# Four transformer layers on one core: transposed scores and one-hot matmuls of the cross attention issued in rounds of four row groups, with both pairs of banks taken together

## What was changed

Each round takes both pairs of banks first. Then come the score matmuls of groups 0 to 3, then the one-hot matmuls of groups 0 to 3; each pair is signalled after its second one-hot matmul. The number of matmuls and their operands are the same.

```diff
                     for r in range(HG + 1):
                         if r < HG:
-                            for p in range(2):
-                                key = ("R", l, b, "cs", r, p)
-                                pair = take(*key)
-                                for u in range(2):
-                                    g = 2 * p + u
-                                    pe.matmul(pair[0:LC, u * N:(u + 1) * N], kblk[group(g), r * LC:(r + 1) * LC],
-                                              qT[group(g), :], start=True, stop=False)
-                                for u in range(2):
-                                    g = 2 * p + u
-                                    mm = pe.matmul(pair[0:LC, u * N:(u + 1) * N], neghot[group(g), r * P:r * P + LC],
-                                                   mT4[group(g), :], start=False, stop=True)
-                                mm.then_inc(*filled(*key))
+                            at = [take("R", l, b, "cs", r, p) for p in range(2)]
+                            for g in range(G):
+                                pe.matmul(at[g // 2][0:LC, g % 2 * N:(g % 2 + 1) * N],
+                                          kblk[group(g), r * LC:(r + 1) * LC], qT[group(g), :], start=True, stop=False)
+                            for g in range(G):
+                                mm = pe.matmul(at[g // 2][0:LC, g % 2 * N:(g % 2 + 1) * N],
+                                               neghot[group(g), r * P:r * P + LC], mT4[group(g), :],
+                                               start=False, stop=True)
+                                if g % 2 == 1:
+                                    mm.then_inc(*filled("R", l, b, "cs", r, g // 2))
```

## The computation

```python
x = _L0_xcond_ref(x, ...); x = _L1_xcond_ref(x, ...)
x = _L2_xcond_ref(x, ...); x = _L3_xcond_ref(x, ...)
# cross attention of layer 0: B = 4, N = 512, S = 77, NH = 16 heads of hd = 8
q_c = _ln(x) @ W_qc + b_qc
k_c, v_c = jnp.split(_ln(context) @ W_kvc + b_kvc, 2, axis=-1)
...
c_attn_w = jax.nn.softmax(jnp.einsum('bhqd,bhsd->bhqs', q_c, k_c) * scale, axis=-1)
c_attn_out = jnp.einsum('bhqs,bhsd->bhqd', c_attn_w, v_c)
```

## Where the time went without the edit

| | before |
|---|---|
| time, median of 3 (lowest to highest) | 2078.92 us (2076.02 to 2080.08) |
| profiled execution: its time, its span | 2066.63 us, 2064.5 us |
| TensorE matmul busy (PE) | 1703.0 us, 82% |
| VectorE busy (DVE) | 1210.9 us, 59% |
| ScalarE busy (ACT) | 810.0 us, 39% |
| mean granted clock of TensorE | 0.808 |
| chain that ended last | PE 60%, DVE 21%, ACT 9%, issue 6% |

### Profiler output for the unedited kernel

One profiled execution on the slowest core, in us unless ns is written; L12 is line 12 of the kernel. 1 busy time (PEld: TensorE's weight loads), 2 busy tenths in 40 slices (PEclk: granted clock), 3 DMA queues, 4 the chain that ended last, 5 costly groups with the idle time before them and its releaser, 6 DMA issues.

```text
span 2064.5 us, 26891 instructions
## 1 busy us (share of the span) xinstructions
PE 1703.0 (82%) x9750; PEld 723.7 (35%) x9750; DVE 1210.9 (59%) x4073; ACT 810.0 (39%) x994; POOL 295.0 (14%) x373
## 2 busy tenths in 40 slices
PE   3877988878879778878887889798989898998976
PEld 1312233424444444434433232333333332424243
DVE  4887766415164476585678866676756565663141
ACT  0053545551313223222245354454535444455512
POOL 1001110202020211210111201121201202101010
PEclk8587989888875677675687688898989899899976
DMA  5101100000000000100100101001010101000000
GB/s 194 45 4 48 36 13 2 2 1 8 1 25 1 0 1 1 47 0 1 31 19 1 48 29 37 12 19 30 13 36 1 48 1 48 1 1 9 5 6 5
DMA packets 23370, 42.99 MB, mean 21 GB/s; under 512 B 5883, under 2 KB 16187, under 8 KB 22856
## 3 DMA queue, kind: packets, MB, share of 16 engines
q1 hardware_dynamic: 22664, 36.17, 6.6%
q10 hardware_dynamic: 576, 5.11, 0.6%
HBM read 30.18 MB, written 11.08 MB: 20 GB/s over the span
## 4 chain that ended last, share of the span: by engine, by line
PE 60%; DVE 21%; ACT 9%; issue 6%; POOL 1%; DMA 1%; SPq 1%; ACTq 0%; DVEq 0%; POOLq 0%
PE ps L796 7%; DVE mx L1500 5%; PE ps L814 4%; PE ps L778 4%; PE ps L691 4%; PE ps L869 3%; PE ps L961 3%; PE ps L783 3%; PE ps L882 3%; PE ps L950 3%; ACT ptc L1092 3%; PE ps L873 3%; PE ps L846 2%; PE ps L731 2%; PE ps L628 2%
## 5 line engine op out<-in xcount | busy, mean ns | idle before, releaser
L1034 ACT ACTIVATE pt<-ps 128x1024 f32<-128x1024 f32 x384 | 389.5, 1025 | 473.9 <-PE ps L778 283.2
L1500 DVE TENSOR_REDUCE mx<-ps 128x1 f32<-128x512 f32 x512 | 323.3, 684 | 92.2 <-PE ps L691 91.2
L691 PE MATMUL ps<-kstack,qstack 48*128 48x512 bf16 x768 | 222.1, 446 | 64.7 <-DVE mx L1500 27.2
L796 PE MATMUL ps<-pt,vs 128*16 128x512 f32 x1536 | 222.3, 653 | 0.4 <-ACT pt L1034 0.4
L1497 DVE CUSTOM_DVE_ANT_0 ps<-ps,smask 128x512 f32<-128x512 f32 x256 | 171.4, 716 | 69.8 <-PE ps L691 69.4
L778 PE MATMUL ps<-qstack,kstack 51*128 51x512 bf16 x768 | 171.0, 419 | 28.9 <-ACT gact L1113 7.5
L691 PEld LDWEIGHTS ps<-kstack,qstack 48*128 48x128 bf16 x768 | 49.3, 96 | 285.2 <-issue 135.0
L1566 DVE RECIPROCAL mrden<-ps 128x16 f32<-128x16 f32 x64 | 16.4, 256 | 196.5 <-PE ps L814 196.2
L1522 DVE TENSOR_REDUCE cmx<-ps 128x8 f32<-128x616 f32 x96 | 76.3, 797 | 71.6 <-PE ps L852 36.8
L1614 DVE MAX8 top<-late 128x8 f32<-128x77 f32 x256 | 42.2, 229 | 108.2 <-ACT late L993 108.2
L1092 ACT ACTIVATE ptc<-ps,kbias 77x1024 f32<-77x1024 f32 x64 | 67.9, 1107 | 84.1 <-PE ps L882 74.3
(11 more groups left out here) (221 smaller groups left out, 2678.6 us busy)
## 6 DMA issues: line engine op xcount, KB each, us to landing
qk_parts<-split SPq DMA_DIRECT2D x72, 128.0 KB, 2.4
qstack<-qk_parts SPq DMA_DIRECT2D x48, 96.0 KB
kstack<-qk_parts SPq DMA_DIRECT2D x48, 96.0 KB
qstack<-qk_parts SPq DMA_DIRECT2D x48, 64.0 KB
kstack<-qk_parts SPq DMA_DIRECT2D x48, 64.0 KB
w<-in_w ACTq DMA_DIRECT2D x1, 1856.0 KB, 11.6
w<-in_w ACTq DMA_DIRECT2D x1, 1728.0 KB, 17.2
qstack<-qk_parts SPq DMA_DIRECT2D x48, 32.0 KB
```

The source lines that it names most:

```text
L691: pe.matmul(take(*key)[:, :], qstack[r:r + STACK_Q, j * N + t * P:j * N + (t + 1) * P], kstack[r:r + STACK_Q, j * N:(j + 1) * N], start=Tr ...
L796: mm = pe.matmul(ob[o_r:o_r + VS, :], vs[:, (kt * H + hh) * VS:(kt * H + hh + 1) * VS], pt[:, o_p:o_p + N], start=kt == 0, stop=kt == TT - 1)
L1034: act.activation(pt[:, o_p:o_p + 2 * N], bank_of(*key)[:, :], ACT.Exp, scale=SCALE)\
L1500: dve.tensor_reduce(m1, bank[:, :], AX_X, ALU.max).then_inc(*emptied(*key))
```

## Expected

TensorE was taken as the seldom idle engine, working in program order. Round 0 delays of 10 x 1.15 = 11.5 us, a third absorbed, gave about +8 us: 2086 us, slower by 0.35%, range 2073 to 2094 us.

## On the chip

Change in run time: +0.75%.

| | before | after |
|---|---|---|
| median (lowest to highest), 6 executions each | 2076.51 us (2061.54 to 2080.08) | 2089.64 us (2087.56 to 2094.99) |
| ratio, 95% interval | | 1.0075 [1.0043, 1.0107] |
| profiled execution: its time, its span | 2066.63 us, 2064.5 us | 2087.67 us, 2085.5 us |
| mean granted clock | 0.808 | 0.806 |

The kernel is slower by 13.1 us, or 0.75%.

A forecast was written before the change was run, and what follows sets the result against it.

The forecast's parts named there:

- Four row groups already run at once, so the new order wins nothing: Score and one-hot matmuls of a round: already follow each other in 1.90 us where both pairs are free; little left to win.
- The strongest way to the other side: Half of 48 rounds lose 0.6 us each to queued second-pair matmuls, none afterwards: -14 against +8, 2072 us; chance of faster 0.17.
- TensorE takes its work in program order: TensorE around the change: the seldom idle engine, said to run its work in program order; no size given.
- In round 0 the first exponent starts 1.15 us later, in ten of twelve batches: Round 0 of the cross attention: first exponent moves from 1942.32 to 1943.47 where an attention step stands ahead; 11.5 us in all.
- The delay is handed on: After round 0: TensorE's next attention scores need the bank that the late exponent frees, and round 1 the one they fill.
- A third of the 11.5 us is absorbed where VectorE sets the pace: Round 0 delays, ten times 1.15 us: a third is let be absorbed where VectorE sets the pace, leaving about +8 us.
- Rounds 1 to 3 stay as they are: Rounds 1 to 3: the second pair's own four matmuls set the round's end before and after, ScalarE waiting anyway; no change.

## Looking back

### Why the prediction was right, and which terms of it were off

**The main cause is the wait for the second pair of PSUM banks ahead of all matmuls of a round.** With only that wait moved and the matmuls left in their old order the kernel took 2086.88 us (ratio 1.0086 [1.0054, 1.0119]); with the new order and the second pair taken where its scores begin it took 2078.13 us (1.0018 [0.9977, 1.0058]). The full change took 2089.64 us (1.0075 [1.0043, 1.0107]). In the traces round 0 has the larger part of it: in ten batches its first exponent starts later, by 11.2 us in all.

The forecast was 2086 us, 7.1 us above the 2078.92 us then known for the kernel before (the terms summed to about +8); the rise was 13.1 us. That the two times lie only 3.6 us apart is in part luck, as the median of the kernel before came out 2.4 us lower with more executions.

- *Four row groups already run at once, so the new order wins nothing.* Right. With both pairs taken ahead and the old order, at 1959.80 us, the eight score instructions went out together (eight weight loads in 0.28 us) and the eight one-hot instructions after them, as with the new order. The strongest way to the other side, a gain of 14 us from matmuls of the second pair no longer stuck behind one-hot matmuls of the first, didn't occur: the new order without the wait had a ratio of 1.0018, with an interval that reaches down to 0.9977, or -4.8 us.
- *TensorE takes its work in program order.* Not for these matmuls: in the round just named four one-hot matmul instructions stood ahead of four score instructions of other row groups and started after them (score matmuls from 1959.83 us, one-hot from 1960.72 us). The waits for banks did hold all work behind them.
- *In round 0 the first exponent starts 1.15 us later, in ten of twelve batches.* Right: 1.12 us on average in exactly ten (0.89 to 1.46 us), and 0 in the two without a self attention step ahead. ScalarE's wait for the one-hot matmuls rose from 14.7 us to 25.8 us.
- *The delay is handed on.* Right for the next step: the next attention scores wait for the bank that the late exponent frees, 11.6 us in ten places where it was 1.4 us in six.
- *A third of the 11.5 us is absorbed where VectorE sets the pace.* The share was taken from no row, and the traces don't bear it out inside the four rounds. With the change in round 0 alone the time from the start of round 0 to the last value product, added over twelve batches, grew by 7.9 us while it held 5.5 us less at the half clock; at the price worked out below that is about 7.9 + 2.7 = 10.6 us, of the 11.2 us by which the first exponents came later. What is absorbed behind it stays open: the median of that kernel rose by 4.8 us, with an interval from 0 to 15.6 us, and two executions at the same mean granted clock as some of before were 7.5 and 10.6 us above those.
- *Rounds 1 to 3 stay as they are.* This is the term that was wrong beyond the noise: it was put at nothing, and with the change in those rounds alone the median was 5.9 us above before (1.0055 [1.0024, 1.0085]), or 3.0 us on average against executions at the same mean granted clock. At the full clock a step from one round's exponent to the next took about 0.1 us longer in many batches. It is seen where the score matmuls start: 0.14 us after the exponent that they wait for instead of 0.04 us. With both pairs taken together the trace has a semaphore instruction in TensorE's queue (0.05 us long) between that exponent and the first weight load; with each pair taken by itself the weight load carries the wait. The chain that ended last, of the kernel before (exponents L1092, scores L869) and then of the one after (L1090, L866):

```profile
1953.81 1.12 ACT ptc L1092
1954.93 0.04 issue
1954.98 1.65 PE ps L869 x3
```

```profile
253.07 1.94 ACT ptc L1090 x2
255.01 0.14 issue
255.14 1.10 PE ps L866 x8
```

**The clock moves time about.** In the profiled executions the time from the start of round 0 to the last value product, added over the twelve batches, grew by 18.5 us. It holds 9.2 us more at the half granted clock (1.2 GHz); three steps from round to round that each spent some 3.4 us more at it took 1.70 to 1.79 us longer, so 9.2 us are worth about 4.6 us, an estimate. With 11.2 us of round 0 and 1.7 us of small steps that makes 17.5 us. Outside these rounds the largest difference between the two profiled executions is one batch of layer 1, which the change doesn't touch. The windows of that batch, before and after (us, then busy time and instructions of PE, PEld, DVE, ACT and POOL, the granted clock, DMA share, GB/s):

```profile
708.90:852.50 143.60, 110.59 (x684) 65.58 (x684) 88.46 (x504) 43.12 (x77) 30.64 (x37) 0.74 0.06 14
```

```profile
706.90:866.70 159.80, 129.00 (x684) 73.04 (x684) 88.65 (x504) 43.24 (x77) 30.62 (x37) 0.64 0.05 13
```

The same instructions take 16.2 us longer at a granted clock of 0.64 instead of 0.74. The rest of the kernel got 13.7 us faster (21.0 - 18.5 - 16.2), with 32 us less at the half clock there. That batch took 157.6 to 159.8 us in the four kernels that take both pairs together somewhere, and 143.6 and 143.7 us in the two that don't; with one trace of each, whether the change causes that or chance does stays open. The 31 executions of the kernel before spread over 26 us by themselves, from 2056 to 2082 us, and most of that goes with their granted clock. Against executions of before at the same mean granted clock the whole change costs 16.4 us on average, both pairs taken with the old order 15.7 us, and the new order with the second pair taken late 0.4 us. So the cause, the wait, is shown by kernels that differ in it. How the 13 us divide isn't settled: round 0 has 11.2 us by the later exponents, 9 us at the same clock (two executions) and 4.8 us by the median of the kernel with the change in round 0 alone; rounds 1 to 3 have 1.7 us by the steps at full clock, 3.0 us at the same clock and 5.9 us by the median.

### What to carry to other kernels

Take a buffer where its first user stands, not where the first user of its sibling stands: a wait moved up holds back the work that could have run under it, here 1.1 us ten times. Before reordering matmuls to make row groups run at once, look in the timeline whether they already do. A fall in the busy time of an engine (here 27.8 us on the score matmuls) can be pure overlap with an idle gap in front. Where executions scatter with the granted clock, compare those at the same clock too: by the medians the change in round 0 alone can't be told from nothing, and at the same clock it was 7.5 and 10.6 us slower.

### What the runs showed of the hardware

Matmuls of different row groups did not start in program order. With both pairs taken and the old order, four score, four one-hot, four score and four one-hot instructions stood in the program. The timeline shows eight score matmuls from 1959.83 us and the first one-hot matmul at 1960.72 us, so the score matmuls of groups 2 and 3 passed the one-hot matmuls of groups 0 and 1. It was so in all 48 rounds of that trace. In the kernel before, the same order of the source ran as eight and eight in 19 of 48 rounds and in four other interleavings in the rest, so the order was not fixed by the program. The Trainium skill, "TensorE: Matmul & The Clock Gate", Part 3, section "The mechanism", says that weight loads are pulled ahead into row groups that don't conflict and that the matmuls themselves start and end strictly in program order. The eight loads within 0.28 us agree with the first half; on the second the starts in this trace differ from the page, and the measurement decides (the ends are modelled in the profile and say nothing).

A round of 16 such instructions (fp32, 32 rows, 512 columns, four row groups) took 1.89 to 1.96 us at the full clock whichever way they were ordered, once both pairs were free: 1.04 + 0.86 us in the kernel before, and in the kernel after 1.10 + 0.86 us or, where TensorE had not been waiting,

```profile
250.12 1.03 PE ps L866 x8
251.15 0.86 PE ps L869 x8
```

One pair alone was filled no faster. In round 0 of the kernel before, the first scores start at 1940.32 us and the first exponent 2.00 us later (1942.32 us), though the second pair's scores start only at 1941.57 us; in the kernel after, with both pairs filled at once, it is 1.98 us (1960.17 to 1962.15 us). So what the first pair lost is the wait, and nothing by being filled together with the second. The scores of the kernel before:

```profile
1940.32 1.08 PE L869 MATMUL ps<-qT,kblk 32*77 32x512 f32 x4
```

Two banks taken one right after the other, where TensorE had to wait for them, delayed the first matmul by 0.1 us: in rounds 1 to 3 it started 0.14 to 0.17 us after the end of the exponent that held them where both pairs were taken together, and 0.04 to 0.05 us after it where each pair was taken by itself and TensorE waited for the first.
